# A hyena, channel mix, linear attention and expert kernel: a new order of work in its opening, and a bias added by VectorE

## What was changed

In `hyena` and `long_filter`, each engine's stream of the opening is put in another order: the three MLP layers of the filter come earlier against the work on batch 0, and the later filter stages are yielded in smaller pieces (two samples products, one filter transform) between the projections and convolutions of batch 0. ScalarE gets one Sin of a single column right behind the Exps, ahead of its first wait for the MLP. TensorE's first pipeline step does `project(0)` and `project(1)` of batch 1 each ahead of a `forward`, and its wait for the whole filter moves behind them. In the expert block the products of a row of ones with the bias `eb2` go, `eb2` is loaded to all 128 partitions, and VectorE adds it where it copied before.

```diff
--- before.py
+++ after.py
@@ -1310,14 +1310,15 @@
     tb1 = ph.sb("tb1", [EXPERTS, HID])
     eb1 = ph.sb("eb1", [P, FT])
     tb2 = ph.sb("tb2", [EXPERTS, D])
-    eb2 = ph.sb("eb2", [1, D])
+    eb2 = ph.sb("eb2", [P, D])
     small = [(gb[:, 0, :], ln_g), (gb[:, 1, :], ln_b),
              (b1[:, :, :].rearrange("p a b -> p (a b)"), b1_d),
              (b2[:, :, :].rearrange("p a b -> p (a b)"), b2_d),
              (b2row[:, :], b2row_d.unsqueeze(0).broadcast_to([P, D])),
              (gw1[:, :, :].rearrange("p a b -> p (a b)"), gw1_d), (gb1[:, :], gb1_d),
              (gw2[:, :, :].rearrange("p a b -> p (a b)"), gw2_d), (gb2[:, :], gb2_d), (esel[:, :], esel_d),
-             (delta[:, :], delta_d), (tb1[:, :], tb1_d), (eb1[:, :], eb1_d), (tb2[:, :], tb2_d), (eb2[:, :], eb2_d)]
+             (delta[:, :], delta_d), (tb1[:, :], tb1_d), (eb1[:, :], eb1_d), (tb2[:, :], tb2_d),
+             (eb2[:, :], eb2_d.broadcast_to([P, D]))]
     mb1 = ph.sb("mb1", [P, BATCH, FT])
     hsum = ph.sb("hsum", [P, DH, NBLK])
     hm = ph.sb("hm", [P, DH, TEAM])
@@ -1787,7 +1788,8 @@
             dve.tensor_copy(gP[:, :], pT[0][:, 0:TEAM]).then_inc(mix_done, 1)
             dve.tensor_tensor(mb1[:, team, :], pT[0][:, TEAM:TEAM + TEAM * FT].rearrange("p (f b) -> p b f", b=TEAM),
                               eb1[:, :].unsqueeze(1).broadcast_to([P, TEAM, FT]), ALU.add)
-            dve.tensor_copy(mb2[:, team, :], pT[1][:, :].rearrange("p (b d) -> p b d", b=TEAM))
+            dve.tensor_tensor(mb2[:, team, :], pT[1][:, :].rearrange("p (b d) -> p b d", b=TEAM),
+                              eb2[:, :].unsqueeze(1).broadcast_to([P, TEAM, D]), ALU.add)
             dve.wait_ge(mix_done, 2 * t + 1)
 
             wait(dve, mw_mm, CHUNKS * (t - 1))
@@ -1949,8 +1951,7 @@
                           stop=True)
             for b in range(TEAM):
                 to = pT[1][:, b * D:(b + 1) * D]
-                pe.matmul(to, gB[:, b, :], tb2[:, :], start=True, stop=False)
-                mm = pe.matmul(to, ones[0:1, :], eb2[:, :], start=False, stop=True)
+                mm = pe.matmul(to, gB[:, b, :], tb2[:, :], start=True, stop=True)
             mm.then_inc(spread_mm, 1)
 
         def mix_chunks(v):
@@ -2084,7 +2085,7 @@
 
 
 
-    grid, ks, in_loaded, rest_loaded = shared
+    grid, ks, idle, in_loaded, rest_loaded = shared
     ph = Phase(nc, ctx, "lf", room)
     tcol = ph.sb("tcol", [P, KT, 2])
     dec = ph.sb("dec", [P, D])
@@ -2155,7 +2156,8 @@
                 mm = pe.matmul(pk[k % 2][:, x, :], samples[:, x, k * P:(k + 1) * P], wo[:, :],
                                start=True, stop=True)
             mm.then_inc(mm_done, 1)
-        yield
+            if k % 2:
+                yield
         pe.wait_ge(rest_loaded, REST_COUNT)
         pe.wait_ge(v, VALUES)
         for k in range(KT):
@@ -2182,6 +2184,8 @@
             for q in range(2):
                 last = act.activation(env[:, k, q, :], dec[:, :], ACT.Exp, scale=tcol[:, k, q:q + 1])
         last.then_inc(act_done, 1)
+
+        act.activation(idle, dec[:, 0:1], ACT.Sin, scale=0.0)
         yield
         for l in range(3):
             act.wait_ge(v, LAYER * (l + 1))
@@ -2231,6 +2235,8 @@
         for k in range(KT):
             dve.wait_ge(mm_done, 3 + k + 1)
             step(dve.tensor_tensor(kf[:, k, :, :], pk[k % 2][:, :, :], env[:, k, :, :], ALU.mult))
+            if k == 1:
+                yield
         step(dve.tensor_tensor(kf[0:1, 0, 0, :], kf[0:1, 0, 0, :], fb[:, :], ALU.add))
         step(dve.tensor_tensor(ke[:, 0, :, :, :], kf[:, 0:QT, :, :], kf[:, QT:KT, :, :], ALU.add))
         step(dve.tensor_tensor(ke[:, 1, :, :, :], kf[:, 0:QT, :, :], kf[:, QT:KT, :, :], ALU.subtract))
@@ -2309,7 +2315,8 @@
     out_mm, z_done = ph.sem("out_mm"), ph.sem("z")
     added = ph.sem("added")
     in_loaded, rest_loaded = ph.sem("in_loaded"), ph.sem("rest_loaded")
-    lf = long_filter(nc, ctx, Room(nc, spectra_at), transform_banks, consts, (grid, ks, in_loaded, rest_loaded), *filter_args)
+    lf = long_filter(nc, ctx, Room(nc, spectra_at), transform_banks, consts, (grid, ks, hf[0][:, 0, 0:1], in_loaded, rest_loaded),
+                     *filter_args)
 
 
     ORDER = [(DH, "x1", 0), (2 * DH, "v", 0), (DH + 1, "x1", 1), (2 * DH + 1, "v", 1), (0, "x0", 0), (1, "x0", 1)]
@@ -2495,32 +2502,36 @@
 
         filt = lf["scalar"](act)
         next(filt)
+
+        next(filt)
         front.apply(act, x, x, 0, 0)
+        next(filt)
         take(0)(0, 0)
-        next(filt)
         take(1)(0, 0)
         act.wait_ge(padded, 1)
         act.wait_ge(in_loaded, IN_COUNT)
         keep_up(0)(0, 0)
         first_tap(0)(0, 0)
+
         next(filt)
         keep_up(1)(0, 0)
         first_tap(1)(0, 0)
         keep_up(2)(0, 0)
         first_tap(2)(0, 0)
-        next(filt)
         keep_up(3)(0, 0)
         first_tap(3)(0, 0)
         keep_up(4)(0, 0)
         front.apply(act, x, x, 0, 1)
         first_tap(4)(0, 0)
+
+        next(filt)
         keep_up(5)(0, 0)
+        first_tap(5)(0, 0)
+        next(filt)
         keep_vt((0, 1))(0, 0)
+        next(filt)
         keep_vt((2, 3))(0, 0)
         next(filt)
-        first_tap(5)(0, 0)
-        for _ in range(KT - 1):
-            next(filt)
         take(0)(0, 1)
         take(1)(0, 1)
         steps = Steps(act, BATCH, AHEAD, BEHIND, body)
@@ -2640,23 +2651,28 @@
         dve.memset(up[0][:, 0:2], 0.0)
         dve.memset(up[1][:, 0:2], 0.0).then_inc(padded, 1)
         filt = lf["vector"](dve)
+        next(filt)
         front_stats(0, 0)
         next(filt)
         next(filt)
         dve.wait_ge(in_loaded, IN_COUNT)
         conv(0)(0, 0)
         conv(1)(0, 0)
+
         next(filt)
         fold_vx(0)(0, 0)
+        front_stats(0, 1)
         conv(2)(0, 0)
+        next(filt)
         conv(3)(0, 0)
         fold_vx(1)(0, 0)
+        conv(4)(0, 0)
+
         next(filt)
-        front_stats(0, 1)
-        conv(4)(0, 0)
-        for _ in range(KT):
-            next(filt)
+        next(filt)
         conv(5)(0, 0)
+        next(filt)
+        next(filt)
         dve.wait_ge(rest_loaded, REST_COUNT)
         dve.wait_ge(lf["twice"], KT)
         steps = Steps(dve, BATCH, AHEAD, BEHIND, body)
@@ -2762,13 +2778,7 @@
                                        stop=h == DH - 1)
                 mm.then_inc(out_mm, 1)
 
-        def body(do):
-            do(-1, project_out)
-            do(0, forward(1))
-            do(1, project(0))
-            do(1, project(1))
-            do(0, forward(2))
-            do(1, project(2))
+        def later(do):
             do(0, inverse(0))
             do(0, forward(3))
             do(1, project(3))
@@ -2783,21 +2793,36 @@
             do(1, forward(0))
             do(2, turn(1))
 
+        def body(do):
+            do(-1, project_out)
+            do(0, forward(1))
+            do(1, project(0))
+            do(1, project(1))
+            do(0, forward(2))
+            do(1, project(2))
+            later(do)
+
         filt = lf["tensor"](pe)
         next(filt)
+        next(filt)
         turn(0)(0, 0)
+        next(filt)
         turn(1)(0, 0)
-        next(filt)
         pe.wait_ge(in_loaded, IN_COUNT)
         project(0)(0, 0)
         project(1)(0, 0)
+
         next(filt)
         project(2)(0, 0)
+        next(filt)
         project(3)(0, 0)
+        project(4)(0, 0)
+
         next(filt)
-        project(4)(0, 0)
         project(5)(0, 0)
+        next(filt)
         turn_vx((0, 1))(0, 0)
+        next(filt)
         turn_vx((2, 3))(0, 0)
         next(filt)
         turn(0)(0, 1)
@@ -2808,9 +2833,20 @@
         pe.wait_ge(padded, 1)
         pe.wait_ge(rest_loaded, REST_COUNT)
 
-        pe.wait_ge(lf["done"], lf["count"])
-        steps = Steps(pe, BATCH, AHEAD, BEHIND, body)
+        def opening(do):
+            do(1, project(0))
+            do(0, forward(1))
+            do(1, project(1))
+            do(0, forward(2))
+            do(1, project(2))
+
+            pe.wait_ge(lf["done"], lf["count"])
+            later(do)
+
+        steps = Steps(pe, BATCH, AHEAD, BEHIND, opening)
         steps.skip(2)
+        steps.head(1)
+        steps.body = body
         steps.rest()
 
     return {"sync": sync, "gpsimd": gpsimd, "scalar": scalar, "vector": vector, "tensor": tensor,
```

## The program it belongs to

```python
# hyena block, u is (8, 1024, 256)
up = jnp.einsum('bld,de->ble', u, in_w) + in_b
uc = lax.conv_general_dilated(up.transpose(0, 2, 1), short_w[:, None, :], ...)   # 3 taps
x0, x1, v = (uc[:, :D], uc[:, D:2 * D], uc[:, 2 * D:])
h = jnp.sin(freq * (z @ mlp_w1 + mlp_b1))
h = jnp.sin(freq * (h @ mlp_w2 + mlp_b2))
h = jnp.sin(freq * (h @ mlp_w3 + mlp_b3))
k = ((h @ mlp_wo) * _decay(t)).T
vx = v * x1
y = jnp.fft.irfft(jnp.fft.rfft(vx, n=n) * jnp.fft.rfft(k, n=n), n=n)[..., :L]
out = jnp.einsum('bld,de->ble', ((y + vx * filt_bias) * x0).T, out_w) + out_b
...
# expert block: g is (batch, experts)
mW2 = W2 + jnp.einsum('be,ehf->bhf', g, TW2)
mb2 = b2 + g @ Tb2
```

## Baseline

| | |
|---|---|
| time, median of 3 runs | 2893.03 us (2889.87 to 2895.51) |
| profiled execution, its own time | 2898.47 us |
| span of the trace | 2896.5 us |
| PE busy | 2747.6 us (95%) |
| DVE busy | 1715.9 us (59%) |
| ACT busy | 1431.0 us (49%) |
| POOL busy | 675.2 us (23%) |

### Profiler output for the unedited kernel

One profiled execution on the slowest core, in us unless ns is written; L12 is line 12 of the kernel. 1 busy time (PEld: TensorE's weight loads), 2 busy tenths in 40 slices (PEclk: granted clock), 3 DMA queues, 4 the chain that ended last, 5 costly groups with the idle time before them and its releaser, 6 DMA issues.

```text
span 2896.5 us, 43097 instructions
## 1 busy us (share of the span) xinstructions
PE 2747.6 (95%) x16116; PEld 2116.5 (73%) x16116; DVE 1715.9 (59%) x3382; ACT 1431.0 (49%) x2352; POOL 675.2 (23%) x677
## 2 busy tenths in 40 slices
PE   5799999869999999999999999999999999999997
PEld 2355565547777778778888787878787877788897
DVE  6699899747766666654535353535344444556565
ACT  3444434336654444445656555555555465545453
POOL 0244445447741111100102010111101010111122
PEclk8899999989999999999999999999999999999999
DMA  2145565535741011120101042412243134587641
GB/s 90 44 88 116 117 136 103 122 82 134 167 109 45 29 43 43 40 100 1 44 15 44 15 165 77 158 59 95 96 144 131 59 117 152 176 255 240 205 109 59
DMA packets 176299, 291.36 MB, mean 101 GB/s; under 512 B 13107, under 2 KB 136965, under 8 KB 166928
## 3 DMA queue, kind: packets, MB, share of 16 engines
q1 hardware_dynamic: 150160, 238.95, 25.1%
q0 software_dynamic: 25984, 50.34, 9.8%
HBM read 188.59 MB, written 67.11 MB: 88 GB/s over the span
## 4 chain that ended last, share of the span: by engine, by line
PE 76%; DMA 6%; DVE 6%; POOL 4%; issue 4%; ACT 3%; SPq 1%; POOLq 0%; DVEq 0%; ACTq 0%
PE t_pg L98 8%; PE t_pg L100 8%; PE t_pg L99 8%; PE t_pH L98 4%; PE t_pH L100 4%; PE t_pH L99 4%; PE t_pH L1254 4%; PE t_pH L1256 4%; PE t_pH L1255 4%; DMA hy_pm<-hy_pm 4%; PE la_pA L98 2%; POOL hy_yf L2388 2%; PE t_pT L1964 2%; PE t_pT L1931 2%; PE la_pA L100 2%
## 5 line engine op out<-in xcount | busy, mean ns | idle before, releaser
L1231 DVE TENSOR_TENSOR t_gp_lo<-t_gp_lo_whole,t_gp_hi 128x512 fp32r<-128x512 f32 x512 | 413.7, 810 | 719.6 <-ACT t_gp_hi L1226 717.3
L1221 ACT ACTIVATE t_gp_lo_whole<-t_pg,t_b 128x512 f32<-128x512 f32 x384 | 261.9, 682 | 411.3 <-PE t_pg L100 406.1
L98 PE MATMUL t_pg<-t_hp_hi,t_w_lo 128*128 128x512 f32 x1024 | 408.8, 399 | 0.0
L100 PE MATMUL t_pg<-t_hp_hi,t_w_hi 128*128 128x512 f32 x1024 | 405.1, 396 | 0.0
L99 PE MATMUL t_pg<-t_hp_lo,t_w_hi 128*128 128x512 f32 x1024 | 405.0, 396 | 0.0
L1226 ACT ACTIVATE t_gp_hi<-t_gp_lo_whole 128x512 fp32r<-128x512 f32 x512 | 323.7, 632 | 16.2
L1254 PE MATMUL t_pH<-t_w_hi,t_gp_lo 128*128 128x256 f32 x1024 | 290.8, 284 | 0.0
L1256 PE MATMUL t_pH<-t_w_hi,t_gp_hi 128*128 128x256 f32 x1024 | 287.5, 281 | 0.0
L1255 PE MATMUL t_pH<-t_w_lo,t_gp_hi 128*128 128x256 f32 x1024 | 287.4, 281 | 0.0
L98 PEld LDWEIGHTS t_pg<-t_hp_hi,t_w_lo 128*128 128x128 f32 x1024 | 194.2, 190 | 48.9 <-ACT t_gp_lo_whole L1221 10.1
L100 PEld LDWEIGHTS t_pg<-t_hp_hi,t_w_hi 128*128 128x128 f32 x1024 | 194.2, 190 | 45.0
(11 more groups left out here) (255 smaller groups left out, 5311.3 us busy)
## 6 DMA issues: line engine op xcount, KB each, us to landing
t_tw<-expert_rows_dram SPq DMA_DIRECT2D x64, 1024.0 KB, 7.3
hy_pm<-hy_pm POOLq DMA_DIRECT2D x64, 512.0 KB, 4.8
t_xres<-x_after SPq DMA_DIRECT2D x32, 512.0 KB, 5.4
t_base<-base_rows_dram SPq DMA_DIRECT2D x64, 256.0 KB, 7.6
batch_weights<-t_mw SPq DMA_DIRECT2D x64, 256.0 KB, 2.3
t_raw<-batch_weights SPq DMA_DIRECT2D x128, 128.0 KB, 6.5
hy_x<-u_dram SPq DMA_DIRECT2D x16, 512.0 KB, 6.4
hy_zy<-u_dram POOLq DMA_DIRECT2D x8, 1024.0 KB, 9.6
```

Source lines behind the costliest of these rows:

```text
L98: pe.matmul(out, w_lo, x_hi, start=start, stop=False)
L100: return pe.matmul(out, w_hi, x_hi, start=False, stop=stop)
L1221: act.activation(self.g[s], self.pg[s][:, :], ACT.Gelu_apprx_tanh, bias=bias).then_inc(self.g_done, 1)
L1231: dve.tensor_tensor(self.gp[s][1][:, :], self.g[s], self.gp[s][0][:, :].bitcast(F32), ALU.subtract).then_inc(self.lo_done, 1)
```

## A guess before measuring

No engine is full in the opening; a chain through filter and batch 0, mostly on VectorE, bounds it, and TensorE is full in the expert block. 2893 - 22 (opening) - 3.5 (bias) = 2867.5, say 2868 us, between 2858 and 2881.

## On the chip

New time over old: 0.9903, so faster.

| | before | after |
|---|---|---|
| time, median of 4 runs | 2894.27 us (2889.87 to 2897.33) | 2867.70 us (2865.78 to 2870.86) |
| ratio after / before | | 0.9903, 95% interval 0.9891 to 0.9915 |
| span of the trace | 2896.5 us | 2866.4 us |

The change makes the kernel 1.0% faster. The four lines of the page of the kernel after, in 40 slices of 71.7 us: what changes most is the first two, where TensorE goes from 5 and 7 tenths to 6 and 9, and VectorE from 6 and 6 to 7 and 8.

What follows compares the result with a forecast made beforehand.

Steps and rivals of the forecast that it cites:

- The start of the first products: Opening: first products of the pipeline start near 90 us against 113.86, minus 24 us, with the copy by GpSimd.
- the pipeline keeps the head start: Pipeline behind the opening: one chain to the end, so what the opening gives should be kept.
- collisions between ScalarE and VectorE: Opening: colliding waits between the two engines may take some of the 24 us, so 22 are kept.
- The third sine: Filter MLP in the opening: third sine placed near 41 us, 15 to 16 us sooner.
- Convolutions of batch 0: Opening: batch 0 itself starts its convolutions about where it did.
- counter-case: Opening: batch 0's norm and evacuation come about 7 us later, no idle time filled in return; 2900 us.
- What carries the gain: Opening: earlier range reductions named first, filter transforms spread between convolutions; 22 us kept together, neither part sized alone.
- The bias: Expert block, TensorE busy 60.00 of 60.00 us: eight products of 256 columns go, about 3.5 us saved.
- The sum: Whole kernel: 2893 - 22 - 3.5 = 2867.5 us, say 2868.
- The way to the other side: Opening: norm behind the first reduction, evacuation behind the second sine; 2900 us; chance of slower 0.02.

## Looking back

### Why the prediction was right, and which of its steps were wrong

**The main cause, shown.** The kernel went from 2894.27 to 2867.70 us (ratio 0.9903, 0.9891 to 0.9915) because in the opening (filter and batch 0, ahead of the first pipeline step) VectorE's idle time ahead of the first products fell from 49.1 to 25.5 us at equal work (64.91 and 64.66 us), so that they start at 90.25 instead of 113.86 us. With the new order alone and the bias left as before the kernel took 2868.48 us (the kernel before, measured beside it and the next two, 2897.28), and the first products started at 90.23 us. Most of it is the place of the later filter stages (products with the decay, transforms of the filter, their turns) in the streams of the engines, moved together with the second norm of batch 0. With those spread and the MLP as late as before the start was at 96.23 us, 17.6 us sooner, and the kernel took 2872.37 us; with the MLP early and the later stages in their old blocks it was at 109.61 us, 4.25 us sooner, and the kernel took 2884.23 us. In the old blocks the filter transforms stood in TensorE's stream behind projections and transposes that waited for ScalarE: they began 15.2 us after their operands were ready (74.56 to 89.80 us), with the new order 0.14 us after (65.37 to 65.51 us).

**The start of the first products, forecast near 90 us: right (90.25 us)**, and so was the claim that the pipeline keeps the head start: the end of the hyena block came 23.9 us sooner. The 2 us that the forecast held back for collisions between ScalarE and VectorE did not show; 22 us should have been 24.

**The third sine, forecast near 41 us, 15 to 16 us sooner: mis-sized.** It started at 44.24 us, 11.75 us sooner than before (55.99). The three range reductions ended at 41.23 us, about where that forecast needs them, though the second and the third matmul of the MLP took 3.64 us each, where the third took 1.93 us before. But the third sine stood in ScalarE's stream behind the copy of projection 0 out of PSUM and the first tap of its convolution, which the forecast had not held against it, and waited 3.0 us for them. It cost nothing: TensorE worked at projections 0 and 1 until 45.7 us and went on to the products with the decay, which need the sine, without a gap.

**Convolutions of batch 0, forecast to start "about where they did": wrong.** The first one started at 44.48 us instead of 40.65, 3.8 us later. The norm was pushed behind the first reduction (ScalarE applied it at 22.05 us instead of 19.22), and the second half of the transposes behind the third matmul of the MLP, so that projection 0 started at 36.74 us instead of 32.50. The forecast had this delay, but only in its counter-case. VectorE made it good later: between the first convolution and the first turn of the spectra it had no gap of over 1.4 us.

**What carries the gain: not weighed by the forecast.** It named the earlier reductions and sines first, and placed the later stages by adding up durations along the streams. That had the start right, but an earlier MLP by itself is worth 4.25 us of 23.6: VectorE had convolutions and folds to do in the meantime, and the transforms still stood behind the projections and transposes. Even the 4.25 us is not far above the scatter, since two kernels with the old opening start at 113.86 and 112.25 us. The spreading by itself is worth 17.6 us, and the two together 1.7 us more than their sum. (Both kernels had the new bias and the new first step as well, which act only behind the start of the first products.)

**TensorE's first pipeline step: no term of the forecast.** With its old order put back TensorE stood idle 4.42 us ahead of the forward and started it at a granted clock of 0.50, and the second products came 10.79 us behind the first and not 8.75. Whether that reaches the end of the hyena block stays open: from the first products to there the five kernels with the new order took 495.1 to 498.2 us and the three with the old one 497.5 to 500.1.

**The bias, forecast as 3.5 us for eight products: right in kind, low in size.** The term was priced with products of the hyena block at full clock, 0.45 us each. Between the first and the fourth place where the bias is made, the two kernels with these products took 914.5 and 912.9 us, and the five without them 908.7 to 909.1 us: on average 4.8 us for six products, 0.8 us each, so an estimate of 6.4 us for all eight. With 64 more of them the kernel took 51.9 us more, 0.81 us each. The whole-kernel times by themselves don't show the eight: with the new opening the kernel took 2868.48 us with them and 2867.70 us without. At single places it varies: the stretch from the first to the second is 2.5 us shorter with two products gone, from the second to the third 0.9 us. The granted clock is the reason that the rows show: 1.00 ahead of them, 0.58 and 0.57 in the next 8 us, 0.50 in the kernel with 64 more. TensorE was busy all the time; what ran ahead of the fall were sixteen records of 2 columns over 8 rows and then products over 8 rows and 1 row. Of the large matmuls behind them, with 512 columns, the rows show 0.43 us from start to start at the lower clock and 0.23 us at the higher. The Trainium skill, "TensorE: Matmul & The Clock Gate", section "Back-to-back issue gap", gives as the gap of an isolated matmul N / 1.2 ns cold and N / 2.4 + 2.5 ns warm, which for 512 columns is 427 and 216 ns; the trace agrees with the first and is slightly above the second.

**The sum.** 23.9 us at the end of the hyena block and an estimated 6.4 us for the bias make 30.3 us, and the two traces differ by 30.1 us, but that agreement is partly luck. Of the 23.9 us only 20.3 were left at the first place of the bias, since the score products of the attention block, which the change doesn't touch, took 419.9 us before and 424.3 after (419.8 with the opening alone); 26.1 us stood at the fourth place, and the last 4.0 us came behind it, where two products are worth 1.6. The medians differ by 26.6 us, and the ratio says 24.6 to 31.5 us. The forecast of 2868 us met the median within 0.3 us by luck in the terms: it had the opening at 22 us and the bias at 3.5 us, both low, and took them from 2893.03 us, where the median of before came out as 2894.27; scatter in stages that it didn't look at took the rest back.

**The way to the other side, in which batch 0 comes about 7 us later, no gap is filled and the kernel takes 2900 us:** the delay came, 3.8 us at the first convolution, but the gaps were filled.

### What to carry to other kernels

In a pipeline fill, look for the stage whose operands are ready long before it starts, and for what stands ahead of it in the in-order stream of its engine; moving the independent chain's stages between the others paid 17.6 us, while finishing its first part 12 us sooner paid 4.25 us. Weigh a fill by the idle time of the engine that does most of the work in it, from its start to the first step. Price small products by rows at the place where they stand, not by the same shape in a dense stage.

### What the runs showed of the hardware that was not expected

- TensorE lost its clock while it was busy without a gap. With products over 1 row and 8 rows the granted clock was 0.50 from 1641 to 1659 us in the kernel with 72 bias products instead of 8, the last 5.3 us of it with large matmuls again. In the kernel before, four products of 256 columns and the small ones ahead of them left it at 0.58 and 0.57 over 8 us. Two products fewer shortened the half-speed stretch behind them from 4.9 to 2.7 us at the first place; at the second it stayed at 5.3 us.
- The load of a function table (1.28 us) that belongs to a sine ran 4.7 us ahead of it, without waiting for what the sine waits for (11.51 and 16.24 us, in the kernel without the early Sin). The Trainium skill, "ScalarE: Activation LUTs", section "What ACT_TABLE_LOAD costs", gives about 1283 ns for the load, and the trace agrees; a drain of 1380 ns, which it adds to each switch, doesn't show here: in the kernel after the last Exp ends at 11.30 us, the load runs from 11.31 to 12.59 us and the next activation starts at 12.60.
- Four kernels with the new opening reached the first products at 90.23, 90.25, 91.12 and 91.22 us. The difference arose in the first two projections (9.04, 9.03, 9.93 and 10.04 us for the same 16 records): the weight loads in them take 0.34 us at first and 0.19 us later, and the change comes at 40.9 us in the two fast cases and at 42.6 and 42.7 us in the others. These are the two levels that weight loads show in the expert block at granted clocks of 0.50 and 1.00 (0.33 and 0.19 us). But the profile's clock column reads 1.00 for the whole stretch, so that it was the clock is inferred from the durations.
